# Two normalized graph layers over one 10000 x 10000 matrix: scaling y after the next sign, and adding the last sums on VectorE, four tiles at a time

## The chip, the cores and the metric

One Trainium2 chip, of which the program uses one core. The metric is the device time of one execution in microseconds (us). The core's engines are TensorE (PE, its weight loads are PEld), VectorE (DVE), ScalarE (ACT), GpSimd (POOL) and SyncE (SP); each works through its own instructions in order, and they wait for each other by semaphores.

## What is computed

The reference, cut to what matters (N = 10000 rows, 128 features, everything float32):

```
x = layernorm(x + relu(adj @ (item @ W_item.T + b_item) + x @ W_user.T + b_user))
d = sum(adj, axis=1) ** -0.5
x = layernorm(x + relu((d[:, None] * adj * d[None, :]) @ x @ W))
```

`adj` is 10000 x 10000 float32 (400 MB) and nearly empty: each entry off the diagonal is nonzero with probability 0.0002, some two or three to a row, and the diagonal is filled. layernorm subtracts the mean of a row and divides by sqrt(variance + 1e-5).

## The kernel before

The rows are worked in 79 tiles of 128 (tile 78 has 16 rows). **The stream.** SP loads each row tile of `adj` in four pieces of 128 x 2500 into a ring of seven. Iteration i runs the stages of several tiles at once: ACT takes the sign of tile i's four pieces (`sign`, L912), PE folds the signs into bit masks (L673), DVE finds the nonzero positions (`find`, `entries`), GpSimd gathers the values and the item rows (L607, L611), PE multiplies them (`aggregate`, L701), and ends layer 1 for tile i-5: `residual` on DVE (to L1195), `sq` on ACT (L974), `norm` on DVE in iteration i+1 (L1201). So x1, layer 1's result, stands in `xall`. PE then makes x1 @ W (`multiply_W1`, L744), ACT scales it by d into y (`scale_y`, L926), keeps it in `zacc`, and sends it to `y_scratch` in HBM (`store_y`, L921). ACT does that for tile i-6, after the fourth sign of iteration i and before `sq`.

**Layer 2** needs for each row tile the y rows of its nonzero columns. The nonzeros of a tile are split by column into five bands. Bands 0 to 3 hold two tiles in one list of 128 (a "chunk": 64 rows for the even tile, 64 for the odd one); band 4, the lowest columns, has a chunk for each tile. There are 239 chunks. For each of them GpSimd gathers 128 rows of y (`gather_y`, L577) into one of eight buffers `Gy`, DVE builds a 128 x 128 table of positions and values (`scatter2`, L1227), and PE multiplies the two (`product`, L754). 168 chunks are done "early", four to an iteration, while the stream still runs or drains: a chunk may be gathered seven iterations after its band's last y tile and its lists are there, its products go to PSUM one iteration later (`sum_chunks`), and DVE adds them to `zacc` after that (`add_sums`, L1235, L1239). The iterations from 79 to 86 have no signs left and drain the stages; below they are called the drain.

**The end.** 71 chunks are left, most of bands 0 (40) and 1 (28), with 137 products. PE goes through the tiles in order: one or two products of the tile into a bank, and then `ident @ zacc` into the same bank (L819), which adds what was summed early. ACT takes relu of the bank times d (L991) into `zacc` (semaphore `s_u`), DVE adds x1 and takes mean and variance (L1341 to L1343), and in batches of four tiles ACT takes the root (L979), DVE inverts it (L1322, L1323), ACT normalizes (L985), and SP stores (L494). GpSimd's gather of a left chunk waits until the chunk eight before it has been multiplied (`s_rest`).

Of the kernel before, what the change touches and what calls it, by code (L numbers as in the profile page):

```python
# [7 lines left out]
P = 128  # L8
# [4 lines left out]
ALU = mybir.AluOpType  # L13
# [19 lines left out]
OB = 4  # L33
FLAG_AT = 8
# [4 lines left out]
def gnn_kernel(nc, x, adj, item, W_item, b_item, W_user, b_user, W1, out):  # L39
# [33 lines left out]
    STAGES = 8  # L73
# [72 lines left out]
    order += number(range(NT), [u for u in units if u not in order])  # L146
    assert len(order) == len(units)
    rest_of = [in_turn(t, range(NEARLY, len(order))) for t in range(NT)]
# [10 lines left out]

    def last_use(c):  # L160
        return tiles_of(order[c])[-1]
# [8 lines left out]
    with ExitStack() as ctx:  # L170
# [34 lines left out]
        std2, rstd2, nmr2 = [after_stream(NT) for n in range(3)]  # L205
        M2late = [after_stream(P) for c in range(NEARLY, len(order))]

# [71 lines left out]
        stats = sb("stats", [P, 6])  # L279
        sq = [sb(f"sq{b}", [P, 2]) for b in range(2)]  # L280
# [13 lines left out]
        psL2 = [bank[n][:, 0:D] for n in (7, 0, 1, 6)]  # L294
# [45 lines left out]
        s_M2late = sem("late_scatter_ready")  # L340
        s_half = sem("lower_halves_multiplied")
# [101 lines left out]

        batches = [list(range(b, min(b + OB, NFULL))) for b in range(0, NFULL, OB)] + [[NT - 1]]
        NSTORED = 16 * len(batches)
# [8 lines left out]
        def _(sp):  # L454
# [33 lines left out]
            done = 0  # L488
            for batch in batches:
                done += len(batch)  # L490
                sp.wait_ge(s_o, done)
                t0, n = batch[0], len(batch)
                if t0 < NFULL:
                    sp.dma_start(out[t0 * P:(t0 + n) * P, :].rearrange("(b p) d -> p b d", p=P),  # L494
                                 zacc[:, t0:t0 + n, :]).then_inc(s_ost, 16)
                else:
                    sp.dma_start(out[rows(t0), :], zacc[0:REST, t0, :]).then_inc(s_ost, 16)
# [32 lines left out]
        def _(pool):  # L530
# [34 lines left out]
            def gather_y(c):  # L565
                b, n = order[c]
                known = min((LAST_TILE[b] + 1) * P, N)
                if c - GRING >= NEARLY:
                    pool.wait_ge(s_rest, last_use(c - GRING) + 1)
                else:  # L570
                    pool.wait_ge(s_L2, max(c - (GRING - 1), 0))
# [5 lines left out]
                pool.indirect_dma_start(G2[c % GRING][:, :], None, y_dram[0:known, :],  # L577
                                        bass.IndirectOffsetOnAxis(ap=index, axis=0),
                                        bounds_check=known - 1, oob_is_err=False).then_inc(s_G2[c % GRING], 16)
# [43 lines left out]

            wait_stored(NT - 1)
            for c in range(NEARLY, len(order)):
                gather_y(c)
# [30 lines left out]
        def _(pe):  # L657
# [88 lines left out]
            def product(into, c, t, tables, first, last):  # L746
# [5 lines left out]
                pe.wait_ge(s_G2[c % GRING], 16 * (c // GRING + 1))  # L752
                h = half(order[c][0], t)
                return nc.tensor.matmul(into, tables[h, :], G2[c % GRING][h, :], start=first, stop=last)  # L754
# [51 lines left out]
            pe.wait_ge(s_y, NT)  # L806
            nhalf = 0
            for t in range(NT):
                if t in bare:
                    pe.wait_ge(s_scaled, bare.index(t) + 1)  # L810
                pe.wait_ge(s_u, max(t - (len(psL2) - 1), 0))
                into = psL2[t % len(psL2)]
                ahead_of = [c for c in rest_of[t] if place(order[c][0], t) < 2]
                after = [c for c in rest_of[t] if place(order[c][0], t) == 2]
                if not ahead_of:
                    ahead_of, after = after, []
                for c in ahead_of:
                    product(into, c, t, M2late[c - NEARLY], c == ahead_of[0], False)
# [85 lines left out]
        def _(act):  # L904
# [34 lines left out]
            for i in range(ITERS):  # L939
# [6 lines left out]
                if live(i - 2):  # L946
                    own_rows(i - 2)
# [494 lines left out]
```

## Time and profile before

| | |
|---|---|
| three executions, median (lowest to highest) | 1369.79 us (1368.88 to 1373.28) |
| the profiled execution, its own time | 1371.46 us |
| its span, first to last instruction | 1369.8 us |
| PE, DVE, ACT, POOL busy | 84%, 74%, 65%, 54% of the span |
| the 16 DMA engines busy | nearly all the time up to 1120 us, about a tenth to a quarter after it |
| the part after the drain | from 1234.0 us |

Busy shares are averages over parts with different limits. The 1.7 us between the profiled execution's own time and its span lie outside all rows.

### The profile page before, as it was taken

Reading aid. Unit: us, or ns where it says so; the run is one execution under the profiler, and the core shown is the slowest. Engines: PE = TensorE matmul, PEld = TensorE weight load, DVE = VectorE, ACT = ScalarE, POOL = GpSimd, SP = SyncE. Lnnn points to the kernel's source line nnn. Section 1 sums busy time; section 2 is a strip of 40 time slices with the busy share of each in tenths; the row PEclk is TensorE's granted clock in tenths of the full one; section 3 lists DMA queues with packets and bytes.
Section 4 is the critical chain, followed back from the end, with each engine's and each line's share of the span. In section 5 each row is a group of like instructions: output and inputs, shape, how many; then the busy total and the mean of one; then the engine's idle time right before and its main releaser. Section 6 shows DMA issues by size and latency. Waiting matters only on the chain. (4 is left out here: it accounts for less than half of the span.)

```text
span 1369.8 us, 22206 instructions
## 1 busy us (share of the span) xinstructions
PE 1148.6 (84%) x5299; PEld 728.5 (53%) x5299; DVE 1011.1 (74%) x5286; ACT 893.7 (65%) x1289; POOL 742.7 (54%) x912
## 2 busy tenths in 40 slices
PE   3788888898878887788888788988888989689997
PEld 1455555555555555555555455555555556456665
DVE  3577777877777778887778877787887887646465
ACT  6677777777777767767776666776766664004444
POOL 1344444435444556764775564476767665654563
PEclk9677777767787769877888777787788775555555
DMA  9999999999999999999999999999999970011222
GB/s 383 405 411 398 394 407 400 381 387 410 403 401 409 392 381 400 385 379 396 392 381 385 368 366 362 399 402 368 373 360 370 357 228 25 25 29 46 59 63 60
DMA packets 111480, 443.10 MB, mean 323 GB/s; under 512 B 23604, under 2 KB 64108, under 8 KB 71348
## 3 DMA queue, kind: packets, MB, share of 16 engines
q1 hardware_dynamic: 66004, 410.46, 75.4%
q0 software_dynamic: 22816, 20.92, 5.3%
q10 hardware_dynamic: 22528, 10.25, 2.7%
q8 instruction: 48, 0.79, 0.2%
q14 instruction: 84, 0.69, 0.1%
HBM read 441.75 MB, written 10.24 MB: 330 GB/s over the span
## 5 line engine op out<-in xcount | busy, mean ns | idle before, releaser
L912 ACT ACTIVATE signs<-arena 128x2500 bf16<-128x2500 f32 (+1 forms) x316 | 720.5, 2280 | 55.1 <-DMA arena<-in_adj_dram 54.7
L673 PE MATMUL bank<-signs,pow 128*128 128x500 bf16 (+1 forms) x1580 | 525.1, 477 | 162.2 <-ACT signs L912 161.5
L673 PEld LDWEIGHTS bank<-signs,pow 128*128 128x128 bf16 (+1 forms) x1580 | 161.1, 115 | 387.4 <-ACT signs L912 193.8
L611 POOL DMA_INDIRECT G<-in_L_gnn_item_feat_dram,jall x237 | 238.7, 1007 | 72.3 <-issue 69.8
L607 POOL DMA_INDIRECT vraw<-in_adj_dram,vix x237 | 228.7, 965 | 75.6 <-issue 71.5
L577 POOL DMA_INDIRECT Gy<-y_scratch,jpair x160 | 160.2, 1001 | 92.7 <-issue 37.8
L601 POOL TENSOR_TENSOR vix<-rel,tile_base 128x3 uint32<-128x3 uint32 x79 | 15.1, 191 | 330.6 <-DVE vall L1171 289.9
L692 PEld LDWEIGHTS bank<-fields,steps_m 128*128 128x128 f32 x474 | 102.7, 290 | 24.2 <-issue 14.1
L936 ACT COPY aggT<-bank 128x128 f32<-128x128 f32 x79 | 20.9, 265 | 121.6 <-PE bank L721 120.3
L974 ACT ACTIVATE sq<-agg 128x2 f32<-128x2 f32 x79 | 16.1, 203 | 127.2 <-DVE agg L1195 123.1
L577 POOL DMA_INDIRECT Gy<-y_scratch,jall x79 | 79.0, 999 | 35.8 <-issue 26.3
L692 PE MATMUL bank<-fields,steps_m 128*128 128x22 f32 x474 | 90.6, 330 | 1.7 <-DVE steps_m L1104 1.7
L1099 DVE COPY fields<-bank 128x21 f32<-128x21 f32 x79 | 14.1, 179 | 104.8 <-PE bank L686 100.1
L1186 DVE SCALAR_TENSOR_TENSOR agg<-own,diag,bank 128x129 f32<-128x129 f32 x79 | 27.5, 348 | 84.0 <-PE bank L701 84.0
L754 PE MATMUL bank<-Gy,My 64*128 64x128 f32 (+1 forms) x516 | 77.5, 328 | 13.1 <-DMA Gy<-y_scratch,jpair 9.4
L701 PEld LDWEIGHTS bank<-G,M 128*128 128x128 f32 x474 | 80.0, 230 | 14.9 <-issue 5.3
L991 ACT ACTIVATE arena<-bank,scales 128x128 f32<-128x128 f32 x79 | 28.7, 364 | 79.8 <-PE bank L754 49.8
L701 PE MATMUL bank<-G,M 128*128 128x129 f32 x474 | 79.6, 313 | 0.0
L754 PEld LDWEIGHTS bank<-Gy,My 64*128 64x128 f32 (+1 forms) x516 | 58.5, 210 | 39.3 <-issue 26.0
L754 PE MATMUL bank<-Gy,arena 64*128 64x128 f32 x274 | 69.0, 491 | 3.9 <-DVE arena L1235 0.7
L926 ACT ACTIVATE arena<-bank,scales 128x128 f32<-128x128 f32 x79 | 28.3, 358 | 66.2 <-PE bank L744 66.2
L1176 DVE TENSOR_SCALAR M<-iota_e,rall,vall 128x128 f32<-128x128 f32 x237 | 68.5, 348 | 3.4 <-DVE vall L1171 0.6
(169 smaller groups left out, 2171.0 us busy)
## 6 DMA issues: line engine op xcount, KB each, us to landing
arena<-in_adj_dram SPq DMA_DIRECT2D x312, 1250.0 KB, 14.0
own<-in_L_gnn_item_feat_dram ACTq DMA_DIRECT2D x78, 64.0 KB, 9.5
y_scratch<-arena ACTq DMA_DIRECT2D x78, 64.0 KB
out_dram<-arena SPq DMA_DIRECT2D x19, 256.0 KB, 2.3
arena<-in_x_dram SPq DMA_DIRECT2D x9, 512.0 KB
vraw<-in_adj_dram,vix POOLq DMA_INDIRECT x237
G<-in_L_gnn_item_feat_dram,jall POOLq DMA_INDIRECT x237
Gy<-y_scratch,jpair POOLq DMA_INDIRECT x160, 3.0
```

What stands on the lines that cost most here:

```text
L577: pool.indirect_dma_start(G2[c % GRING][:, :], None, y_dram[0:known, :], bass.IndirectOffsetOnAxis(ap=index, axis=0), bounds_check=known - ...
L607: pool.indirect_dma_start(vraw[r][:, q:q + 1], None, adj_flat, bass.IndirectOffsetOnAxis(ap=vix[r][:, q:q + 1], axis=0)).then_inc(s_vg[r], 16)
L611: pool.indirect_dma_start(G[r][:, q, 0:D], None, item, bass.IndirectOffsetOnAxis(ap=jall[:, t * CH + q:t * CH + q + 1], axis=0), bounds_ch ...
L673: last = nc.tensor.matmul(psM[t % 2][:, 0:CW], pow2[0:n, blk, :], src[0:n, j * CW:(j + 1) * CW], start=(blk == 0), stop=(blk == NB - 1))
L692: last = nc.tensor.matmul(psF4[:, q, :], steps_m[:, q, :], fields[t % 2][:, :], start=True, stop=True)
L701: last = nc.tensor.matmul(psG, M[t % 2][:, q, :], G[r][:, q, :], start=(q == 0), stop=(q == CH - 1))
L754: return nc.tensor.matmul(into, tables[h, :], G2[c % GRING][h, :], start=first, stop=last)
L912: nc.scalar.activation(signs[k % SIGN_RING][0:n, :], piece[k % ADJ_RING][0:n, :], ACT.Sign, accum_out=sgn_all[0:n, t, p:p + 1]).then_inc(s ...
L926: nc.scalar.activation(zacc[:, t, :], psW, ACT.Copy, scale=scales[:, t, 0:1]).then_inc(s_y, 1)
L991: nc.scalar.activation(zacc[:, t, :], psL2[t % len(psL2)], ACT.Relu, scale=scales[:, t, 0:1]).then_inc(s_u, 1)
L1176: last = nc.vector.tensor_scalar(M[t % 2][:, q, :], iota_e[:, :], rall[:, c:c + 1], vall[:, c:c + 1], ALU.is_equal, ALU.mult)
L1186: nc.vector.scalar_tensor_tensor(out=agg[t % 2][:, 0:C], in0=own[r][:, :], scalar=diag[:, t:t + 1], in1=psG, op0=ALU.mult, op1=ALU.add).th ...
```

## The change

Three things are edited.

**y is scaled behind the next sign.** `scale_y` and `store_y` move from the end of iteration i (tile i-6) to behind the first sign of iteration i+1. Behind them ACT has a new step, `scale_x1`: x1 of the tile, in place in `xall`, times the root of the row's degree (1/d). The last part thus works on values that are all 1/d times as large: relu and layernorm stand a positive factor of a row if epsilon is scaled too (`epsd`). One more stage is added, so a chunk may be gathered early eight iterations after its last tile instead of seven. The order of the early chunks stays, there are again 168 of them, and each set of four comes one iteration later.

**The end works in rounds.** The 71 left chunks are sorted into 20 rounds: for each group of eight tiles its chunks of one band, then those of the next. A round's eight products go to two banks, four even tiles in one, four odd tiles in the other, each with its own quarter. PE multiplies nothing by the identity any more. DVE adds a bank to four tiles of `zacc` in one operation (`add_round`), takes relu and adds x1 for four tiles in one, and then the statistics of each tile (`statistics`, `norm2`). ACT has only the roots and the normalization left. Groups 0 to 2 have one round (band 0), groups 3 to 8 two, group 9 five, three of them for tile 78 alone.

**The gathers are split.** The 31 left chunks of bands 1 to 4 get buffers of their own (`G2late`, zeroed by DVE in four memsets of 128 x 992 in iterations 79 to 82), and are gathered first, without waiting for a buffer. The 40 of band 0 follow through the eight `Gy`, and each waits for the round of the chunk eight before it.

```diff
@@ planning
-        ready = [u for u in units if u not in order and LAST_TILE[u[0]] <= i - 7
-                 and merges[merge_of[tiles_of(u)[-1]]][1] - 1 <= i - 7]
+        ready = [u for u in units if u not in order and u[0] > 0 and LAST_TILE[u[0]] <= i - 8
+                 and merges[merge_of[tiles_of(u)[-1]]][1] - 1 <= i - 8]
@@ GpSimd, behind the early gathers
-            wait_stored(NT - 1)
-            for c in range(NEARLY, len(order)):
+            wait_stored(max(t for t in LAST_TILE if t < NT - 1))
+            pool.wait_ge(s_zlate, ZPARTS)
+            for c in others:
+                gather_y(c)
+            wait_stored(NT - 1)
+            for c in final:
                 gather_y(c)
@@ TensorE, the end
-            for t in range(NT):
...
-                ins = nc.tensor.matmul(into, ident[:, :], zacc[:, t, :], start=False, stop=not after)
...
+            for r, (g0, b, chunks) in enumerate(rounds):
+                banks = psL2[r % len(psL2)]
+                if r >= len(psL2):
+                    pe.wait_ge(s_u, adds_until[r - len(psL2)])
...
+                        ins = product(banks[t % 2][:, n * P:(n + 1) * P], c, t, M2late[c - NEARLY], True, True)
                 ins.then_inc(s_rest, 1)
@@ ScalarE
+                if live(i - 7):
+                    scale_y(i - 7)
+                    store_y(i - 7)
+                    scale_x1(i - 7)
...
-                if live(i - 6):
-                    scale_y(i - 6)
-                    store_y(i - 6)
...
-                nc.scalar.activation(zacc[:, t, :], psL2[t % len(psL2)], ACT.Relu, scale=scales[:, t, 0:1]).then_inc(s_u, 1)
@@ VectorE, the end
+            def add_round(r):
+                banks = psL2[r % len(psL2)]
+                dve.wait_ge(s_rest, r + 1)
+                dve.wait_ge(s_u, adds_until[r - 1] if r else 0)
...
+                        nc.vector.tensor_tensor(zacc[:, at, :], zacc[:, at, :],
+                                                banks[e][:, 0:n * P].rearrange("p (n d) -> p n d", d=P),
+                                                ALU.add).then_inc(s_u, 1)
...
+                link(nc.vector.scalar_tensor_tensor(out=xall[:, at, :], in0=zacc[:, at, :], scalar=0.0,
+                                                    in1=xall[:, at, :], op0=ALU.max, op1=ALU.add))
+                for n, t in enumerate(batches[b]):
+                    got = mark(nc.vector.bn_stats(stats4[n][:, :], xall[:, t, :]))
...
-                link(nc.vector.tensor_tensor(xall[:, t, :], xall[:, t, :], zacc[:, t, :], ALU.add))
-                link(nc.vector.bn_stats(stats[:, :], xall[:, t, :]))
-                nc.vector.bn_aggr(moments[:, t, :], stats[:, :]).then_inc(s_var2, 1)
```

What PE has at the start of the end. The part starts behind the last early products (`My`). Before:

```order
L754 MATMUL bank<-Gy,My 128x128 [waits y_rows_gathered7,scatter2_ready,chunks_multiplied]
L754 MATMUL bank<-Gy,arena 128x128 [waits relu2_ready,y_ready,late_scatter_ready,masks_read,y_rows_gathered0,chunks_summed]
L819 MATMUL bank<-arena,ident 128x128
L754 MATMUL bank<-Gy,arena 128x128 [waits y_rows_gathered0,late_scatter_ready,relu2_ready]
L819 MATMUL bank<-arena,ident 128x128
L754 MATMUL bank<-Gy,arena 128x128 [waits y_rows_gathered1,late_scatter_ready,relu2_ready]
```

And after:

```order
L794 MATMUL bank<-Gy,My 128x128 [waits y_rows_gathered7,scatter2_ready,chunks_multiplied]
L794 MATMUL bank<-Gy,arena 128x128 [waits variance_ready,aggregate_with_diagonal,late_scatter_ready,masks_read,y_rows_gathered0,chunks_summed]
L794 MATMUL bank<-Gy,arena 128x128 [waits y_rows_gathered0,late_scatter_ready]
L794 MATMUL bank<-Gy,arena 128x128 [waits y_rows_gathered1,late_scatter_ready] x2
L794 MATMUL bank<-Gy,arena 128x128 [waits y_rows_gathered2,late_scatter_ready] x2
L794 MATMUL bank<-Gy,arena 128x128 [waits y_rows_gathered3,late_scatter_ready] x2
```

The products by the identity between the tiles are gone, and the wait for ACT's relu (`relu2_ready`) with them.

What GpSimd's queue has behind the early gathers (`chunks_multiplied` is the wait for an early buffer, `rest_summed` that for a left chunk's). Before:

```order
L577 DMA Gy<-y_scratch,jpair 128x128 [waits chunks_multiplied,y_stored2,pair_lists_merged,y_stored1,y_stored0]
L577 DMA Gy<-y_scratch,jpair 128x128 [waits pair_lists_merged,chunks_multiplied] x7
L577 DMA Gy<-y_scratch,jpair 128x128 [waits pair_lists_merged,rest_summed] x60
L577 DMA Gy<-y_scratch,jall 128x128 [waits rest_summed]
L577 DMA Gy<-y_scratch,jpair 128x128 [waits pair_lists_merged,rest_summed] x2
```

And after:

```order
L607 DMA arena<-y_scratch,jpair 128x128 [waits late_buffers_zero,y_stored2,pair_lists_merged,y_stored1,y_stored0]
L607 DMA arena<-y_scratch,jpair 128x128 [waits pair_lists_merged] x23
L607 DMA arena<-y_scratch,jall 128x128
L607 DMA arena<-y_scratch,jpair 128x128 [waits pair_lists_merged] x6
L607 DMA Gy<-y_scratch,jpair 128x128 [waits pair_lists_merged,y_stored2,chunks_multiplied,y_stored1,y_stored0]
L607 DMA Gy<-y_scratch,jpair 128x128 [waits chunks_multiplied,pair_lists_merged] x7
L607 DMA Gy<-y_scratch,jpair 128x128 [waits rest_summed,pair_lists_merged] x32
```

The first chunk that PE multiplies in the last part was the first in this queue and is now the 32nd.

What DVE has at the start of the end, after the change (before, it had three instructions for each tile: TENSOR_TENSOR, BN_STATS, BN_AGGR):

```order
L1363 TENSOR_TENSOR arena<-arena,bank 128x4x128 [waits relu2_ready,rest_summed,own_y_scaled]
L1363 TENSOR_TENSOR arena<-arena,bank 128x4x128
L1369 SCALAR_TENSOR_TENSOR arena<-arena 128x4x128 [waits relu2_ready]
L1372 BN_STATS stats_0<-arena 128x6 [waits vector_steps]
L1372 BN_STATS stats_1<-arena 128x6
L1372 BN_STATS stats_2<-arena 128x6
L1372 BN_STATS stats_3<-arena 128x6
L1375 BN_AGGR arena<-stats_0 128x2 [waits vector_steps]
L1375 BN_AGGR arena<-stats_1 128x2 [waits vector_steps]
L1375 BN_AGGR arena<-stats_2 128x2 [waits vector_steps]
L1375 BN_AGGR arena<-stats_3 128x2 [waits vector_steps]
L1377 TENSOR_TENSOR arena<-arena 128x4 [waits vector_steps]
```

The additions are new work of DVE, and the statistics of four tiles now stand together, with no wait between the four of a kind on the data of another.

## Rows read from the trace of the kernel before

**Rows 1.** The page's part 2: granted clock and DMA share in 40 slices.

```profile
PEclk9677777767787769877888777787788775555555
DMA  9999999999999999999999999999999970011222
```

**Rows 2.** Stretches: us, busy us (count) of PE, PEld, DVE, ACT, POOL; clock, DMA share, GB/s.

```profile
877.00:890.60 13.60, 12.04 (x59) 7.47 (x58) 10.45 (x57) 10.49 (x14) 8.17 (x10) 0.75 1.02 405
...
1042.80:1058.70 15.90, 13.41 (x46) 7.84 (x47) 11.87 (x62) 10.49 (x15) 12.30 (x15) 0.57 0.98 377
```

**Rows 3.** Timeline of the end: start us, us, engine, line, what [idle before <-releaser].

```profile
1339.58 0.87 PE L754 MATMUL bank<-Gy,arena 64*128 64x128 f32 x4
1340.37 0.79 PE L819 MATMUL bank<-arena,ident 128*128 128x128 f32 x2
...
1341.22 0.86 PE L754 MATMUL bank<-Gy,arena 64*128 64x128 f32 x4
...
1342.32 1.64 ACT L985 ACTIVATE arena<-arena 128x128 f32<-128x128 f32 x4
...
1361.55 0.37 ACT L991 ACTIVATE arena<-bank,scales 128x128 f32<-128x128 f32 x1 [2.48 <-PE bank L754]
```

**Rows 4.** Timeline, PE: early products in the drain, and the first of the end.

```profile
1153.63 2.08 PE L754 MATMUL bank<-Gy,My 64*128 64x128 f32 x16
...
1234.03 0.77 PE L754 MATMUL bank<-Gy,arena 64*128 64x128 f32 x2 [0.75 <-DVE arena L1235]
```

**Rows 5.** Timeline, POOL: gathers of y in the drain.

```profile
1191.53 1.00 POOL L577 DMA_INDIRECT Gy<-y_scratch,jall  x1 [0.30 <-issue]
...
1205.99 1.00 POOL L577 DMA_INDIRECT Gy<-y_scratch,jpair  x1 [0.30 <-issue]
1210.08 0.99 POOL L577 DMA_INDIRECT Gy<-y_scratch,jall  x1 [3.09 <-PE bank L754]
...
1223.98 1.01 POOL L577 DMA_INDIRECT Gy<-y_scratch,jpair  x1 [0.30 <-issue]
1226.06 1.00 POOL L577 DMA_INDIRECT Gy<-y_scratch,jpair  x1 [1.06 <-PE bank L754]
```

**Rows 6.** DMA issues: KB each, median us from issue to landing.

```profile
Gy<-y_scratch,jpair POOLq DMA_INDIRECT x160, 3.0
```

**Rows 7.** Groups of DVE by shape, 1120 to 1370 us: count, busy us, mean ns, idle.

```profile
L1341 DVE TENSOR_TENSOR arena<-arena 128x128 f32<-128x128 f32 x79 | 23.4, 296 | 44.1 <-ACT arena L991 43.1
L1342 DVE BATCH_NORM_STATS2 stats<-arena 128x6 f32<-128x128 f32 x79 | 23.3, 295 | 2.7
L1227 DVE TENSOR_SCALAR arena<-iota_e,rpair,vpair 128x128 f32<-128x128 f32 x70 | 20.3, 355 | 0.0
L1343 DVE BATCH_NORM_AGGREGATE arena<-stats 128x2 f32<-128x6 f32 x79 | 14.4, 182 | 2.7
...
L1277 DVE TENSOR_TENSOR arena<-bank,arena 128x395 f32<-128x395 f32 x1 | 0.6, 569 | 0.0
```

**Rows 8.** Timeline, DVE: instructions that follow each other without needing each other's result.

```profile
1159.14 1.66 DVE L1239 TENSOR_TENSOR arena<-arena,bank 128x128 f32<-128x128 f32 x8
...
1180.38 0.15 DVE L1216 COPY rpair<-rall 64x2 f32<-64x2 f32 x1
1180.45 0.15 DVE L1216 COPY vpair<-vall 64x2 f32<-64x2 f32 x1
```

**Rows 9.** Timeline, ACT and PE in one iteration of the stream.

```profile
866.06 2.27 ACT L912 ACTIVATE signs<-arena 128x2500 bf16<-128x2500 f32 x1
...
870.31 2.27 PE L673 MATMUL bank<-signs,pow 128*128 128x500 bf16 x5
870.42 0.27 ACT L936 COPY aggT<-bank 128x128 f32<-128x128 f32 x1 [1.99 <-PE bank L721]
...
876.02 0.37 ACT L926 ACTIVATE arena<-bank,scales 128x128 f32<-128x128 f32 x1 [0.25 <-PE bank L744]
...
877.12 0.20 ACT L974 ACTIVATE sq<-agg 128x2 f32<-128x2 f32 x1 [0.73 <-DVE agg L1195]
```

More of the change, by code:

```diff
@@ L144, in gnn_kernel, with parts, ready_at @@
     bare = [t for t in range(NT) if t not in first_sum]
-    order += number(range(NT), [u for u in units if u not in order])
-    assert len(order) == len(units)
-    rest_of = [in_turn(t, range(NEARLY, len(order))) for t in range(NT)]
+    rounds = []
+    for g0 in range(0, NT, GROUP):
+        for b in reversed(range(NBD)):
+            left = [u for u in units if u not in order and u[0] == b and g0 <= tiles_of(u)[0] < g0 + GROUP]
+            if left:
+                rounds.append((g0, b, list(range(len(order), len(order) + len(left)))))
+                order += left
+    assert len(order) == len(units)
+    others = [c for c in range(NEARLY, len(order)) if order[c][0] > 0]
+    final = [c for c in range(NEARLY, len(order)) if order[c][0] == 0]
+    turn = {c: NEARLY + n for n, c in enumerate(final)}
+    turn.update((c, c) for c in range(NEARLY))
+    round_of = {c: r for r, (_, _, chunks) in enumerate(rounds) for c in chunks}
+    def parts(r):
+        return [sorted(t for c in rounds[r][2] for t in tiles_of(order[c]) if t % 2 == e) for e in range(2)]
+    adds_until = list(itertools.accumulate(sum(1 for p in parts(r) if p) for r in range(len(rounds))))
+    def ready_at(c):
+        return tiles_of(order[c])[-1] + 3
     def slots(i):
@@ L279, in gnn_kernel @@
         stats = sb("stats", [P, 6])
+        stats4 = [sb(f"stats4_{n}", [P, 6]) for n in range(GROUP // 2)]
         sq = [sb(f"sq{b}", [P, 2]) for b in range(2)]
@@ L488, in _ @@
             done = 0
+            out_tiles = out[0:NFULL * P, :].rearrange("(b p) d -> p b d", p=P)
             for batch in batches:
@@ L491, in _ @@
                 sp.wait_ge(s_o, done)
[L492 to L497, printed above, removed]
+                full = [t for t in batch if t < NFULL]
+                sp.dma_start(out_tiles[:, full[0]:full[-1] + 1:2, :], zacc[:, full[0]:full[-1] + 1:2, :]).then_inc(s_ost, 16)
+                if len(full) < len(batch):
+                    sp.dma_start(out[rows(NFULL), :], zacc[0:REST, NFULL, :]).then_inc(s_ost, 16)
             sp.wait_ge(s_flag, 1)
@@ L751, in product @@
                     pe.wait_ge(s_M2late, c - NEARLY + 1)
-                pe.wait_ge(s_G2[c % GRING], 16 * (c // GRING + 1))
+                if c in others:
+                    pe.wait_ge(s_G2late, 16 * len(others))
+                    gathered = G2late[c]
+                else:
+                    n = turn[c]
+                    pe.wait_ge(s_G2[n % GRING], 16 * (n // GRING + 1))
+                    gathered = G2[n % GRING]
                 h = half(order[c][0], t)
-                return nc.tensor.matmul(into, tables[h, :], G2[c % GRING][h, :], start=first, stop=last)
+                return nc.tensor.matmul(into, tables[h, :], gathered[h, :], start=first, stop=last)
             def sum_chunks(i):
@@ new lines, in norm2 @@
+            def norm2(b):
+                at = slice(batches[b][0], batches[b][-1] + 1, 2)
+                dve.wait_ge(s_std2, b + 1)
+                link(nc.vector.reciprocal(rstd2[:, at], std2[:, at]))
+                nc.vector.scalar_tensor_tensor(out=nmr2[:, at], in0=moments[:, at, 0], scalar=-1.0, in1=rstd2[:, at],
+                                               op0=ALU.mult, op1=ALU.mult).then_inc(s_n2, 1)
+            dve.wait_ge(s_acc, NSUMS)
+            for n, t in enumerate(bare):
+                scale_own(t)
@@ new lines, in _ @@
+            dve.wait_ge(s_scaled, len(bare))
+            done = 0
+            for r, (g0, b, chunks) in enumerate(rounds):
+                if r == FLAG_AT + 2:
+                    raise_flag()
+                build_ahead(rounds[min(r + 2, len(rounds) - 1)][2][-1] + 1)
+                add_round(r)
+                if b == 0:
+                    dve.wait_ge(s_u, adds_until[r])
+                    for e in range(2):
+                        statistics(2 * (g0 // GROUP) + e)
+                        if done:
+                            norm2(done - 1)
+                        done += 1
@@ L1350, in _ @@
+            norm2(done - 1)
             dve.wait_ge(s_flag, 1)
```

137 lines of the change are left out of this document (62 added, 75 removed).

## The prediction

> **What bounds the kernel now.** The slices come first: the DMA engines are busy nearly all the time for 32 of 40 slices, a tenth to a quarter after that, and PE's granted clock falls to 0.5, the lower of its two levels (1.2 GHz), in the last seven [rows 1]. So there is a stream, and an end that is not bound by transfers. The stretches then show that the stream's late iterations are not bound by transfers alone either: an iteration of 13.6 us has clock 0.75, one of 15.9 us has 0.57 with PE busy for 13.4 of it [rows 2]. The chain there is PE up to `aggregate`, then DVE's `residual`, ACT's `sq`, the next first sign, PE again.
>
> The end starts at 1234.0 us [rows 4]. Its timeline is the same pattern over and over: the two products of a tile, 0.87 us, the product with the identity, 0.79 us, and a start to start distance of 1.64 us (1339.58 to 1341.22), with PE never idle for long [rows 3]. DVE waits 44.1 us for ACT's relu in it [rows 7]. PE bounds the end, and half of PE's time there is the identity, which is what goes.
>
> **What PE needs after the change.** Eight early products of half chunks, the same form as a new round has, took 2.08 us at the low clock (16 passes) [rows 4]. 137 products are 17 times that, 36 us, where the end before took 1361.5 - 1234.0 = 127.5 us. PE is then far from the bound, and two others come to the front: GpSimd's queue and DVE.
>
> **When the first round can start.** GpSimd's gathers of y follow each other at (1205.99 - 1191.53) / 11 = 1.31 us when nothing holds them [rows 5], so this is the engine's own pace. The early sets come one iteration later, so one more set of four is gathered in the drain. Its first gather waits for the same buffer that the first left chunk waited for before, at 1226.06 [rows 5]. Then:
> - four early gathers: 1226.1 + 4 x 1.31 = 1231.3;
> - the 31 chunks with buffers of their own, which wait for nothing: + 31 x 1.31 = 1271.9;
> - the first four of band 0: the last is issued at 1271.9 + 3 x 1.31 = 1275.8, lands 3.0 us later [rows 6], and its product takes about 0.5: 1279.3 us.
>
> DVE, which finishes the early sums and the fault counts some 30 us before that, stands idle, and PE too. Before, the end began 45 us earlier. The extra early set's products and additions lie in this gap, as do DVE's remaining duties of the drain. The four memsets (992 elements; longer than the 0.57 us of 395 elements [rows 7], at about one element per ns 1.2 us each) fall into iterations in which DVE waits for PE for several us; I take 0, at most 2 us.
>
> **DVE's work from there.** Durations: 296 ns for 128 elements, 569 ns for 395 [rows 7], so 1.02 ns an element and 690 ns for the new 512. Where two instructions do not need each other's result, the next starts earlier: eight additions in 1.66 us are 0.21 us apart, two small copies 0.07 us apart at 0.15 us each [rows 8], some 0.08 us less than the duration. Per round: two additions, 0.61 + 0.69, and 0.05 for the wait, 1.35 us. Per batch of four tiles: relu and x1 0.73 with the wait for its result; four BN_STATS 3 x 0.21 + 0.29 = 0.92; four BN_AGGR, of which three start inside that, 0.36; epsilon 0.12; `norm2` 0.27; together 2.40 us. The trace has no BN_STATS behind a BN_STATS that it needn't wait for, so this spacing is bounded by 0.21 below and the full 0.295 above; BN_AGGR by 0.07 and 0.18. I take the lower ends, since additions of the same size behave so.
> - groups 0 to 2, one round each: 3 x (1.35 + 4.80) = 18.5
> - groups 3 to 8, two rounds: 6 x (2.70 + 4.80) = 45.0
> - 48 of the 71 tables can be built in the drain (six in each of eight iterations); 23 are left, at 0.28 us spacing 6.4, plus the flag 0.4
> - group 9: three rounds for tile 78 at 0.3, two full ones, seven tiles of statistics: 7.3
>
> Sum 77.6 us, or 7.8 a group, while GpSimd supplies a group each 4 x 1.31 = 5.2 us: DVE sets the pace. PE's banks (three pairs) and the eight buffers let the others run ahead. ACT has 79 x 0.41 [rows 3] and 20 roots, below 40 us, hidden. The last statistics end at 1279.3 + 77.6 = 1356.9. From the last relu to the end it was 1369.8 - 1361.55 = 8.25 us [rows 3], with seven normalizations in it; the change leaves seven there too. End: 1365.1.
>
> **The stream.** In iteration i ACT gets y, its DMA issue and `scale_x1` between the first two signs: 0.37 + 0.35 + about 0.4, and with the waits between them 1.2 us. Queued behind them are the second sign and all later ones, and PE waits for these. The rows show the room: the second sign is done at 866.06 + 2.27, PE only turns to it at 870.31, and ACT then idles 1.99 us until PE's transpose is there [rows 9]. So it is hidden. What leaves the iteration's end brings nothing: ACT's y starts at 876.02, but `sq` must wait for DVE until 877.12 with it or without it [rows 9]. What does help a little: one set of four early chunks fewer in the stream, an iteration of 15.9 us that becomes one of about 13.5 [rows 2]; 0 to 2.4 us, I take 1.2.
>
> **Sum.** 1365.1 - 1.2 = 1363.9 us of span against 1369.8, 5.9 us less. The profiled execution itself took 1371.46 and would become 1365.6; the median of the runs, 1369.79, lies 1.7 below the profiled one and becomes 1363.9.
>
> **Rivals.**
> (a) **DVE's instructions do not overlap in the new statistics.** Then a batch costs 4 x 0.295 instead of 0.92 and 4 x 0.182 instead of 0.36, 0.63 us more, 20 times 12.6; and the two additions of 20 rounds 0.08 each, 1.6. Together 14.2: 1378.1, slower than before. It decides from 0.3 us a batch on. For it: the trace never shows two such statistics back to back. Against it: the additions and copies [rows 8]. The Trainium skill, page "VectorE: DVE Perf Modes", section "The DRAIN you can't avoid", says that "the next op does not start until the 8-stage pipe empties", whatever the semaphores, which is this rival; the trace's eight additions in 1.66 us at 0.276 us each do not follow it.
> (b) **ACT's three steps do cost the stream.** In 11 of the first 32 slices the clock is 0.8 or more [rows 1]; PE is then early, and the room behind the second sign may be gone. Some 27 iterations with 0.5 us each are 13 us: 1377.
> (c) **GpSimd sets the pace**, if DVE is much cheaper than I think: last gather issued at 1271.9 + 39 x 1.31 = 1323.0, landed 1326, group 9 and the tail 15.6: 1341.6. It would need DVE below 5.2 us a group, against a sum of rows that says 7.8.
> (d) **The stream gets shorter by more than 1.2 us**, because PE's waits and with them its clock fall out better; two or three more iterations at 13.6 instead of 15.9 us are 6 us: 1358.
> (e) **The 31 gathers without a wait pile up.** The trace never has that many under way. If each took 10% longer, the first round would come 4 us later: 1368, within 0.3% of before. That the change doesn't take PE off the path at all has no support: the 79 products with the identity are gone from its queue.
>
> **Chances.** Forecast, 1356 to 1371, 0.55; (a) 0.13; (b) 0.11; (c) 0.05; (d) 0.09; (e) 0.07. 0.3%, about what a measurement of this kernel can tell from no change, is 4.1 us, so "faster" ends at 1365.7. Of the forecast's 0.55 I give 0.34 to faster, 0.19 to the same and 0.02 to slower. Faster: 0.34 + 0.05 + 0.09 = 0.48, and 0.01 of (e), 0.49. Same: 0.19 + 0.05 of (e) = 0.24. Slower: 0.02 + 0.13 + 0.11 + 0.01 = 0.27. The range runs from inside (d) to the price of (a), 1353 to 1378, and leaves out (c) and the far halves of (a) and (b), some 0.17.
>
> **What would show it.** In the profile after: a gap of about 40 us in PE and 30 us in DVE up to about 1278; 35 gathers at 1.31 us with no wait between 1226 and 1272; first 128x4x128 addition near 1279 at 0.69 us; DVE busy nearly without waits from there to 1357, 6.2 us for an early group and 7.5 to 9 for a later one; BN_STATS starts 0.21 us apart; the last load of `adj` within 3 us of before. It is wrong if BN_STATS stand 0.3 us apart, if the stream's end moves by more than 3 us, or if DVE still waits for PE or ACT inside a group.

## The result, and the profile after

| | before | after |
|---|---|---|
| median of four runs each, us | 1370.64 | 1360.29 |
| lowest to highest, us | 1368.88 to 1373.28 | 1357.41 to 1361.86 |
| ratio after/before, 95% interval | | 0.9921 [0.9896, 0.9945] |
| profiled execution: time, span, us | 1371.46, 1369.8 | 1357.41, 1355.8 |

The change makes the kernel 0.8% faster. The profiled execution of after was the fastest of its four, so its span, 14.0 us under the one before, shows more than the medians, 10.4 us. Where the rest comes from is a question of its own, below.

The slices, against [rows 1], show the same stream. The granted clock reads 5 tenths over the last six slices, where it was seven before. It isn't at the lower level throughout: from the first addition of the end to the last statistic it is 0.55 (the stretches below).

```profile
PEclk9678788887778679888888878778887876555555
DMA  9999999999999999999999999999999971011132
```

GpSimd's queue in the drain (timeline of POOL, after; columns as in [rows 5]):

```profile
1214.69 0.99 POOL L607 DMA_INDIRECT Gy<-y_scratch,jall  x1 [5.10 <-PE bank L794]
...
1220.44 0.99 POOL L607 DMA_INDIRECT Gy<-y_scratch,jall  x1 [0.85 <-PE bank L794]
...
1225.64 1.00 POOL L607 DMA_INDIRECT arena<-y_scratch,jpair  x1 [0.30 <-issue]
...
1264.65 1.00 POOL L607 DMA_INDIRECT arena<-y_scratch,jpair  x1 [0.30 <-issue]
1265.95 1.00 POOL L607 DMA_INDIRECT Gy<-y_scratch,jpair  x1 [0.30 <-issue]
...
1269.85 0.99 POOL L607 DMA_INDIRECT Gy<-y_scratch,jpair  x1 [0.30 <-issue]
```

At 1214.69 and 1220.44 the last two early sets begin. From 1225.64 the 31 chunks with buffers of their own follow each other 1.30 us apart, and only at 1265.95 does band 0, which the first round needs, get its turn. PE and DVE wait for that (timeline of both engines, after):

```profile
1268.65 0.89 PE L794 MATMUL bank<-Gy,arena 64*128 64x128 f32 x4 [34.98 <-DMA Gy<-y_scratch,jpair]
...
1273.27 1.34 PE L794 MATMUL bank<-Gy,arena 64*128 64x128 f32 x8 [1.22 <-DMA Gy<-y_scratch,jpair]
...
1274.25 1.28 DVE L1363 TENSOR_TENSOR arena<-arena,bank 128x512 f32<-128x512 f32 x2 [32.57 <-PE bank L794]
```

The numbers in brackets are the idle times: 35 us of PE, 33 us of DVE. From there DVE runs. One early group and the start of the next, and one later batch (timeline of DVE, after):

```profile
1279.83 1.28 DVE L1363 TENSOR_TENSOR arena<-arena,bank 128x512 f32<-128x512 f32 x2
...
1285.70 1.28 DVE L1363 TENSOR_TENSOR arena<-arena,bank 128x512 f32<-128x512 f32 x2
...
1328.67 0.69 DVE L1369 SCALAR_TENSOR_TENSOR arena<-arena 128x512 f32<-128x512 f32 x1
1329.39 0.87 DVE L1372 BATCH_NORM_STATS2 stats<-arena 128x6 f32<-128x128 f32 x4
1330.17 0.36 DVE L1375 BATCH_NORM_AGGREGATE arena<-stats 128x2 f32<-128x6 f32 x4
...
1347.91 0.16 DVE L1377 TENSOR_TENSOR arena<-arena 128x3 f32<-128x3 f32 x1
```

An early group takes 5.87 us, and four BN_STATS of 281 ns each lie within 0.87 us. DVE's costliest operations of the end, grouped as in [rows 7] (by shape, 1225 to 1356 us), show that among them only the first addition waited:

```profile
L1363 DVE TENSOR_TENSOR arena<-arena,bank 128x512 f32<-128x512 f32 x32 | 20.6, 682 | 33.1 <-PE bank L794 32.6
L1372 DVE BATCH_NORM_STATS2 stats<-arena 128x6 f32<-128x128 f32 x79 | 17.3, 281 | 0.7
L1369 DVE SCALAR_TENSOR_TENSOR arena<-arena 128x512 f32<-128x512 f32 x19 | 13.1, 688 | 0.3
L1375 DVE BATCH_NORM_AGGREGATE arena<-stats 128x2 f32<-128x6 f32 x79 | 7.2, 153 | 0.0
```

And the two stretches of the end (columns as in [rows 2]): in the first, from the first addition to the last statistic, DVE is busy for 70.9 of 73.8 us and PE for half; in the second, from the first of the 31 gathers to the first addition, GpSimd works throughout, while PE and DVE finish the drain, some 10 us each, and then wait.

```profile
1274.25:1348.07 73.82, 35.41 (x260) 30.57 (x257) 70.88 (x296) 31.45 (x90) 35.10 (x34) 0.55 0.27 79
1225.60:1274.25 48.65, 9.92 (x40) 7.04 (x40) 10.78 (x38) 0.00 (x0) 37.33 (x38) 0.50 0.13 30
```

Before, the same kind of stretch had PE busy all the time (1234 to 1361 us of before): 123.82 of 127 us.

```profile
1234.00:1361.00 127.00, 123.82 (x433) 84.50 (x434) 77.52 (x323) 57.92 (x169) 66.20 (x67) 0.50 0.21 58
```

### The profile page after: what moved, and what is told of

It is laid out like the page before. It is cut to its first block and busy times, and to the rows that moved or that the text cites. A ratio compares the mean times of both kernels' runs of the same rounds, so it can differ in the third digit from the quotient of the medians.

```text
span 1355.8 us, 21967 instructions
## 1 busy us (share of the span) xinstructions
PE 1036.9 (76%) x5141; PEld 666.4 (49%) x5141; DVE 1015.9 (75%) x5288; ACT 894.3 (66%) x1288; POOL 742.5 (55%) x912
## 5 line engine op out<-in xcount | busy, mean ns | idle before, releaser
L707 PE MATMUL bank<-signs,pow 128*128 128x500 bf16 (+1 forms) x1580 | 505.5, 463 | 197.6 <-ACT signs L943 194.9
L707 PEld LDWEIGHTS bank<-signs,pow 128*128 128x128 bf16 (+1 forms) x1580 | 158.2, 113 | 413.5 <-ACT signs L943 243.6
L607 POOL DMA_INDIRECT Gy<-y_scratch,jpair x130 | 131.6, 1012 | 43.8 <-issue 38.1
L726 PEld LDWEIGHTS bank<-fields,steps_m 128*128 128x128 f32 x474 | 92.7, 265 | 21.7 <-issue 10.1
L726 PE MATMUL bank<-fields,steps_m 128*128 128x22 f32 x474 | 82.7, 312 | 2.3 <-DVE steps_m L1125 2.3
L794 PE MATMUL bank<-Gy,arena 64*128 64x128 f32 x158 | 25.4, 435 | 54.2 <-DMA Gy<-y_scratch,jpair 41.4
L1132 DVE TENSOR_REDUCE low_all<-bank 128x1 f32<-128x500 f32 x79 | 53.0, 671 | 13.6 <-PE bank L707 13.6
L943 ACT ACTIVATION_READ_ACCUMULATOR signs<-arena 128x1 f32 (+1 forms) x316 | 59.2, 187 | 0.0
L1021 ACT ACTIVATE arena<-arena 128x128 f32<-128x128 f32 x79 | 32.5, 482 | 39.8 <-DVE arena L1383 39.8
```

The costliest lines, as they stand in the source:

```text
L607: pool.indirect_dma_start(into, None, y_dram[0:known, :], bass.IndirectOffsetOnAxis(ap=index, axis=0), bounds_check=known - 1, oob_is_err= ...
L707: last = nc.tensor.matmul(psM[t % 2][:, 0:CW], pow2[0:n, blk, :], src[0:n, j * CW:(j + 1) * CW], start=(blk == 0), stop=(blk == NB - 1))
L726: last = nc.tensor.matmul(psF4[:, q, :], steps_m[:, q, :], fields[t % 2][:, :], start=True, stop=True)
L794: return nc.tensor.matmul(into, tables[h, :], gathered[h, :], start=first, stop=last)
L943: nc.scalar.activation(signs[k % SIGN_RING][0:n, :], piece[k % ADJ_RING][0:n, :], ACT.Sign, accum_out=sgn_all[0:n, t, p:p + 1]).then_inc(s ...
L1021: nc.scalar.activation(zacc[:, t, :], xall[:, t, :], ACT.Identity, bias=nmr2[:, t:t + 1], scale=rstd2[:, t:t + 1]).then_inc(s_o, 1)
```

## The experiments

**How they are compared.** The time of one execution of the same kernel varies by several us, so every profile is also read from a fixed point: the last square root of the stream (ScalarE's `sq`, tile 78), after which no early tile is left to compute. All times in us. e0 to e3 ran side by side on one chip, e4 to e7 on one, e8 alone, each set with runs of the kernel before (medians 1372.75, 1372.53 and, a single run, 1375.91). e7 and e8 are single executions and are read by their profiles alone; e3 leaves the scaling of x1 out and e8 the early sums, so that their results aren't the reference's.

| run | median (runs) | ratio to before | last root at | to first late gather | to first addition | to the span's end |
|---|---|---|---|---|---|---|
| before | 1370.64 (4) | | 1218.7 | 7.4 | | 151.1 |
| after | 1360.29 (4) | 0.9921 [0.9896, 0.9945] | 1213.1 | 12.5 | 61.1 | 142.7 |
| e0 after again | 1362.73 (6) | 0.9915 [0.9883, 0.9947] | 1223.0 | 12.5 | 60.4 | 141.9 |
| e1 y back | 1360.02 (6) | 0.9921 [0.9894, 0.9949] | 1217.9 | 12.0 | 60.0 | 141.4 |
| e2 y, early sets back | 1359.35 (6) | 0.9915 [0.9888, 0.9942] | 1223.2 | 6.3 | 54.2 | 137.1 |
| e3 no x1 scaling | 1359.85 (6) | 0.9909 [0.9881, 0.9938] | 1218.0 | 12.5 | 61.3 | 142.6 |
| e4 round order | 1343.91 (4) | 0.9783 [0.9714, 0.9852] | 1218.9 | 13.2 | 28.6 | 124.0 |
| e5 e4 and e2 | 1339.03 (4) | 0.9772 [0.9706, 0.9837] | 1215.2 | 7.5 | 22.3 | 119.4 |
| e6 linked statistics | 1379.02 (10) | 1.0050 [1.0016, 1.0083] | 1220.3 | 12.5 | 60.8 | 161.6 |
| e7 band 0 twice | 1365.99 (1) | | 1219.8 | 12.5 | 61.8 | 144.5 |
| e8 before, no identity | 1342.53 (1) | | 1218.5 | 6.2 | | 122.4 |

### Was the shorter stream the change's doing? e0, e1, e3

e0 is the changed kernel, unchanged.

> The changed kernel once more, as the measure for the three runs beside it. In its profiled execution the gathers of the end began at 1225.6 us, where the one before the change, with four gathers less ahead of them, began at 1226.1: the stream was about 5.5 us shorter than the prediction had it. Theory A (chance of the granted clock in that one execution: 0.765 against 0.734): this run gives 1359 to 1362 again in the median, and its stream (the square root of the last tile) ends anywhere between 1213 and 1219 us, with the clock. Theory B (the moved y shortens the stream): the last square root lies at 1213 +- 1.5 again, whatever the clock.

Its profiled execution had the last square root almost 10 us later than the first one, with the same code and nearly the same mean clock (0.762 against 0.765). The line in after, and in e0 (timeline of ACT):

```profile
1213.12 0.20 ACT L1012 ACTIVATE sq<-agg 128x2 f32<-128x2 f32 x1 [2.62 <-DVE agg L1216]
```

```profile
1222.98 0.20 ACT L1012 ACTIVATE sq<-agg 128x2 f32<-128x2 f32 x1 [2.62 <-DVE agg L1216]
```

So a stream that is shorter by 5.6 us in one execution says nothing about the change: with the same moved y the last root lies once at 1213 and once at 1223, on either side of the 1218.7 of before. Theory B falls. Theory A's range for it, 1213 to 1219, was too narrow as well, and the median, 1362.7, lies just above its 1359 to 1362. Its "with the clock" isn't seen in the means over the span, which are nearly the same. It is seen where the two executions part, between the roots of tiles 50 and 60: 142.7 us at clock 0.83 in after, 148.6 us at 0.77 in e0 (columns as in [rows 2]; after, then e0).

```profile
802.67:945.39 142.72, 121.16 (x623) 76.93 (x623) 115.69 (x610) 107.91 (x150) 84.69 (x102) 0.83 1.00 393
```

```profile
807.39:955.99 148.60, 125.56 (x601) 79.22 (x602) 115.81 (x610) 108.04 (x150) 88.68 (x107) 0.77 0.99 382
```

From the last root to the end the two executions agree within 0.8 us.

e1 puts y and the scaling of x1 back:

```diff
-                if live(i - 7):
-                    scale_y(i - 7)
-                    store_y(i - 7)
-                    scale_x1(i - 7)
...
                 if live(i):
                     sign(i, 3)
+                if live(i - 6):
+                    scale_y(i - 6)
+                    store_y(i - 6)
+                    scale_x1(i - 6)
```

> The changed kernel with ScalarE's three steps on y and x1 (scale y, store y, scale x1) put back behind the fourth sign, one iteration earlier, where y stood before the change; early sets and the whole end stay as changed. Theory A (the placing of y is worth nothing, the shorter stream was chance): the same time as the changed kernel within 3 us (ratio to the kernel before about 0.992). Theory B (the placing is what shortened the stream by 5.5 us): 5 to 6 us slower than the changed kernel, ratio about 0.996. The rival of the prediction in which y and x1 in the new place hold up the second sign: 5 to 13 us faster than the changed kernel.

The same time: 0.9921 [0.9894, 0.9949] beside 0.9915 [0.9883, 0.9947]. The profile shows why nothing comes of it. Groups of ScalarE over the whole span (busy, mean ns, idle before), first after, then e1:

```profile
L957 ACT ACTIVATE arena<-bank,scales 128x128 f32<-128x128 f32 x79 | 27.4, 347 | 0.9 <-PE bank L778 0.9
L1012 ACT ACTIVATE sq<-agg 128x2 f32<-128x2 f32 x79 | 16.0, 203 | 198.3 <-DVE agg L1216 198.2
```

```profile
L957 ACT ACTIVATE arena<-bank,scales 128x128 f32<-128x128 f32 x79 | 28.4, 360 | 60.1 <-PE bank L778 59.8
L1012 ACT ACTIVATE sq<-agg 128x2 f32<-128x2 f32 x79 | 15.2, 192 | 61.8 <-DVE agg L1216 61.7
```

With y at the iteration's end ScalarE waits 60 us for PE's product there; with y in the new place that wait is gone, and the one for DVE's `residual` at the next instruction is longer. The root comes no earlier, as the prediction had it from [rows 9].

What the place of y does change is the granted clock: 0.746 to 0.770 in e0's six executions, mean 0.760, and 0.741 to 0.757 in e1's, mean 0.746. PE's products of the signs are shorter with it (groups of PE over the whole span, first after, then e1), and its waits for the signs longer by more than that. The higher clock buys no time here.

```profile
L707 PE MATMUL bank<-signs,pow 128*128 128x500 bf16 (+1 forms) x1580 | 505.5, 463 | 197.6 <-ACT signs L943 194.9
```

```profile
L707 PE MATMUL bank<-signs,pow 128*128 128x500 bf16 (+1 forms) x1580 | 524.0, 476 | 169.1 <-ACT signs L943 168.1
```

e3 leaves `scale_x1` out, with VectorE's wait for it.

> The changed kernel without ScalarE's scaling of x1 by 1/d (left out, with VectorE's wait for it): what is normalized at the end isn't the reference's sum. The step takes 0.40 us in each of 79 iterations. Theory A: hidden, the same time within 3 us. The rival in which ScalarE's 1.2 us between the first and the second sign goes into each iteration: a third of it is this step, so some 4 us faster (up to 13 if the step brings the iterations down from their 15.9 us to the 13.5 us ones).

Again the same, 0.9909 [0.9881, 0.9938]. ScalarE's new step is hidden, which refutes rival (b) to within the 4 us that these intervals can tell.

### What the later early sets cost: e2

```diff
-    STAGES = 9
+    STAGES = 8
...
-        ready = [u for u in units if u not in order and u[0] > 0 and LAST_TILE[u[0]] <= i - 8
-                 and merges[merge_of[tiles_of(u)[-1]]][1] - 1 <= i - 8]
+        ready = [u for u in units if u not in order and u[0] > 0 and LAST_TILE[u[0]] <= i - 7
+                 and merges[merge_of[tiles_of(u)[-1]]][1] - 1 <= i - 7]
```

e1's edit is in it too, so e1 is what it is compared with.

> As the run before (the three steps back at their old place), and the early sets of gathers back to one iteration earlier (i - 7, 8 stages), still without band 0. The drain then holds one iteration less; the last early set is issued one iteration earlier, so the late gathers should start 4 x 1.31 = 5.2 us earlier. Since the end runs from the first late gather on at a fixed length (31 gathers, then the first round of band 0), theory A and B both expect 4 to 6 us less than the run with y alone put back. If GpSimd's queue isn't what sets the start of the end, the time stays as in that run.

In the profile the expected step is there: the late gathers begin 6.3 us after the last root, not 12.0 (e1), and the end is 4.4 us shorter (137.07 against 141.44).

```profile
1224.29 0.99 POOL L607 DMA_INDIRECT Gy<-y_scratch,jall  x1 [5.10 <-PE bank L794]
...
1229.49 1.00 POOL L607 DMA_INDIRECT arena<-y_scratch,jpair  x1 [0.30 <-issue]
```

In the medians it isn't (1359.4 against 1360.0, six runs each): the runs' own spread, 8 us, is larger. That the set costs 4 to 5 us is shown at its place, not in the total. Reading from the last root also leaves out what the set, back in the stream, may cost there, for which the prediction took 1.2 us; no run here shows that.

### What bounded the end before: e8

```diff
                 for c in ahead_of:
-                    product(into, c, t, M2late[c - NEARLY], c == ahead_of[0], False)
-                ins = nc.tensor.matmul(into, ident[:, :], zacc[:, t, :], start=False, stop=not after)
+                    ins = product(into, c, t, M2late[c - NEARLY], c == ahead_of[0], not after and c == ahead_of[-1])
```

> The kernel before the change without the 79 products with the identity at the end (the sums of the early chunks are left out of the output; all waits stay). What it tells is what bounded the end before the change. Theory A (PE, by its own products: 1.64 us a tile of which 0.79 is the product with the identity; the prediction's reading): the end gets shorter until the next engine is met, which is GpSimd's queue: 71 late gathers x 1.30 = 92.5 us from 1226 on, last gather issued at 1317.8, +1.0 +3.4 +0.5, tail 8.3: span about 1331, 39 us under the span before (1369.8); from the last square root of the stream to the span's end about 112 us in place of 151. Theory B (the chain through ScalarE and VectorE, or GpSimd's ring waits, paced it, and PE was only along): from the last square root to the end 140 us or more.

The span fell to 1340.9, 28.9 under the profiled one of before, and the end from 151.1 to 122.4 us. So PE did bound the end, as the prediction read it; 79 products at 0.79 us would have been 62 us, and a little over half of that isn't gained, since another engine then sets the pace. Theory A's size was 10 us too good. GpSimd's last gather was issued at 1328.65, 104 us after the first late one (1224.70) and not 91: in the first 38 us it still waits for buffers that PE has to free, some 12 us in all, for instance (timeline of POOL, e8):

```profile
1257.02 1.00 POOL L577 DMA_INDIRECT Gy<-y_scratch,jpair  x1 [2.20 <-PE bank L754]
1258.32 1.00 POOL L577 DMA_INDIRECT Gy<-y_scratch,jpair  x1 [0.30 <-issue]
1263.04 1.00 POOL L577 DMA_INDIRECT Gy<-y_scratch,jpair  x1 [3.73 <-PE bank L754]
```

From 1263 on it runs at 1.31 us a gather without a wait. There is a lesson in the comparison: taking the 79 products away and leaving the order of the gathers gives an end of 122 us, and the change, which also takes them away but gathers 31 chunks first, one of 142. e8 leaves the additions out altogether, where the change gives them to DVE; e4, below, has them and separates the two.

### What bounds the end after: e6, e7, e4

e6 makes each statistic wait for the one before:

```diff
                 for n, t in enumerate(batches[b]):
-                    got = mark(nc.vector.bn_stats(stats4[n][:, :], xall[:, t, :]))
+                    link(nc.vector.bn_stats(stats4[n][:, :], xall[:, t, :]))
                 for n, t in enumerate(batches[b]):
-                    need(got - len(batches[b]) + 1 + n)
-                    last = mark(nc.vector.bn_aggr(moments[:, t, :], stats4[n][:, :]))
-                need(last)
+                    link(nc.vector.bn_aggr(moments[:, t, :], stats4[n][:, :]))
```

> The changed kernel with each BN_STATS and each BN_AGGR of a batch followed by a wait for its own end, as the kernel before the change had them (there 0.33 us from start to start of a BN_STATS and what follows it, 0.21 of a BN_AGGR). A batch then costs 4 x 0.33 + 4 x 0.21 = 2.16 us in place of 1.18: 20 batches, +19 us if VectorE sets the pace from the first addition to the last statistic (theory A): about 1379, slower than before the change; the prediction's rival had priced the loss of overlap at 14.2. If something else sets the pace there (GpSimd's gathers, PE's products; theory B), a part of it is hidden: under 10 us.

Measured 1379.0, ratio 1.0050 [1.0016, 1.0083], slower than before the change, with an end 19.7 us longer than e0's (161.6 against 141.9), where theory A had 19. That the median meets its 1379 so exactly is chance, as the changed kernel's own two medians are 2.4 us apart. The batch (timeline of DVE, e6):

```profile
1336.81 1.28 DVE L1372 BATCH_NORM_STATS2 stats<-arena 128x6 f32<-128x128 f32 x4
1338.12 0.83 DVE L1374 BATCH_NORM_AGGREGATE arena<-stats 128x2 f32<-128x6 f32 x4
```

1.28 and 0.83 us in place of 0.87 and 0.36. Each us of DVE's work in the end is a us of the kernel, and the whole gain of the change hangs on the statistics of four tiles being issued side by side.

e7 issues PE's 79 products of band 0 twice:

```diff
-                        ins = product(banks[t % 2][:, n * P:(n + 1) * P], c, t, M2late[c - NEARLY], True, True)
+                        for k in range(2 if b == 0 else 1):
+                            ins = product(banks[t % 2][:, n * P:(n + 1) * P], c, t, M2late[c - NEARLY], True, True)
```

> The changed kernel with each of PE's 79 products of band 0 at the end issued twice (the second overwrites the first with the same numbers): 79 x 0.26 = 20 us more work of PE. Theory A (PE lies beside VectorE now): no more than 0.5 us on the first addition, the end from the first addition to the last statistic 73 to 75 us as without. Theory B (PE still sets the pace of the end): up to 20 us more.

The 20 us were too high. From the first of the 31 gathers to the span's end PE is busy for 57.1 us instead of 45.3 (46.3 in e0), 11 to 12 us more, at a granted clock of 0.59 and not 0.53 (columns as in [rows 2]; first after, then e7):

```profile
1225.64:1355.80 130.16, 45.30 (x296) 37.58 (x296) 82.35 (x338) 34.65 (x99) 72.44 (x71) 0.53 0.22 62
```

```profile
1232.31:1364.30 131.99, 57.08 (x454) 51.53 (x454) 82.43 (x338) 34.66 (x99) 72.42 (x71) 0.59 0.22 61
```

They make the end 1.8 to 2.6 us longer (144.5 against 142.7 and 141.9): 0.7 to 1.4 us on the first addition, where 0.5 was expected, and 1.2 us in the 73.8 that follow. But for these 2 us PE is off the path.

e4 gathers the late chunks in the order of the rounds:

```diff
-            for c in others:
-                gather_y(c)
             wait_stored(NT - 1)
-            for c in final:
+            for c in range(NEARLY, len(order)):
                 gather_y(c)
...
-                    into, landed_at = G2late[c], s_G2late
+                    into, landed_at = G2late[c], s_G2late[round_of[c]]
...
-                    pe.wait_ge(s_G2late, 16 * len(others))
+                    pe.wait_ge(s_G2late[round_of[c]], 16 * len(rounds[round_of[c]][2]))
```

> The changed kernel with the 71 late gathers in the order in which the rounds use them (groups of eight tiles, band 0 with its group) in place of the 31 others first; each round of the others has its own semaphore. Theory A (the end is GpSimd's 31 gathers, then VectorE's own work, with VectorE idle for 33 us in between): the first addition comes some 8.5 us after the first late gather and not 48.6 us; GpSimd's 71 gathers x 1.30 = 92.5 us are then the bound, last gather issued 91 us after the first, +1.0 +3.4 +0.5 for its products, +1.3 for its addition, two batches of statistics 4.6, tail 7.7: the span ends about 110 us after the first late gather in place of 130: 18 to 20 us faster than the changed kernel, about 1341. Theory B (GpSimd's gap is not what the end waits for, or the ring of eight buffers makes the gathers wait for VectorE instead): less than 8 us.

1343.9 us, ratio 0.9783 [0.9714, 0.9852], and the end 124.0 us, 18 under e0's. From the first late gather to the span's end it is 1342.9 - 1232.05 = 110.9 us, against 110 expected. GpSimd's last gather was issued 94.1 us after its first and not 91, and what follows it took 16.8 us and not 18.5, so that the sum fits better than its parts. Another part was missed: the first addition came 15.4 us after the first late gather and not 8.5, since DVE still had the fault counts to make. It cost nothing, as GpSimd is the bound now, and DVE waits for PE, which waits for a gather (timelines of POOL and DVE, e4):

```profile
1232.05 0.99 POOL L607 DMA_INDIRECT Gy<-y_scratch,jpair  x1 [0.93 <-PE bank L792]
```

```profile
1245.69 0.56 DVE L1299 TENSOR_REDUCE bad<-arena 128x1 f32<-128x395 f32 x1
...
1247.46 1.28 DVE L1361 TENSOR_TENSOR arena<-arena,bank 128x512 f32<-128x512 f32 x2
...
1329.90 1.15 DVE L1361 TENSOR_TENSOR arena<-arena,bank 128x512 f32<-128x512 f32 x2 [2.80 <-PE bank L792]
```

### The version that beats both: e5

e4's edit and e2's together.

> The run before together with y, x1 and the early sets put back one iteration (in the profiles of the first four runs the late gathers then began 6.3 us after the last square root of the stream, not 12.0 to 12.6). Theory A: both gains add, 18 to 20 us for the order and 4 to 6 for the drain: about 1336, some 2.5% under the kernel before the change. If the drain's 5 us are lost in the chance of the stream again, no difference to the run before.

1339.0 us, ratio 0.9772 [0.9706, 0.9837], end 119.4 us. In the profile both gains are there, and of the drain's 5.7 us 4.6 reach the end. The medians, 1339.0 and 1343.9, have runs that overlap (1335.9 to 1341.9 and 1335.9 to 1345.0), so that e5 beats e4 rests on the profile. Both clearly beat the kernel before and the changed one.

## Why the prediction came out as it did

Predicted were 1363.9 us, measured 1360.3. Its steps, with times from the last square root (predicted from 1218.7, measured in after and e0):

- **PE bounds the end before**: held. e8 shortened the end by 28.7 us.
- **PE is off the path after**: held (e7; 35.4 us busy in 73.8). From the first product of the rounds on it was busy for 39.2 us (1268.6 to 1348.1), where 36 were predicted. Its gap was 35.0 us instead of about 40, as PE multiplies each chunk when it lands and not the four together.
- **The extra early set and the 31 gathers**: held closely. First of the 31 at +12.6 predicted, +12.5 measured; first gather of band 0 at +53.2 and +52.8; first addition at +60.6 and +61.1, +60.4. From issue to the product it was 3.4 us (1269.85 to 1273.27) for 3.0.
- **DVE's work**: 77.6 us predicted, 73.8 measured, the largest error of a term in the end. An early group took 5.87 us and not 6.15, one with two rounds and no tables 7.26 (1291.86 to 1299.12) and not 7.50. The rounds were right, the batch was 2.27 and not 2.40: from the first BN_STATS to the first BN_AGGR it took 0.78 us (1329.39 to 1330.17) in place of 0.92, as the first BN_AGGR starts 0.09 us before the last BN_STATS ends, and each BN_STATS was shorter too, 281 ns for 295. Twenty batches make 2.6 of the 3.8. The 23 tables were 23, at 0.26 us in place of 0.28.
- **The tail**: 7.7 us (1348.07 to 1355.8) for 8.25.
- **The stream**: -1.2 us predicted, -5.6 in the one profile. e0, with +4.3 against before for the same code, shows that neither number can be read off one execution. What the medians' gain leaves for the stream, 10.4 - 8.4 = 2.0 us here and 10.0 - 9.2 = 0.8 us in e0, is near the predicted 1.2, but the intervals are 4 us wide to each side: no run here tells the stream of after from that of before. The prediction's test "wrong if the stream's end moves by more than 3 us" was a bad test, because the stream moves by 10 us without any change.

Sum of the end: 146.4 us predicted, 142.7 and 141.9 measured, 151.1 before. The end alone gives 8.4 to 9.2 us; the medians differ by 10.4 and 10.0. The 5.9 us forecast were too few because DVE was priced 3.8 us too dear, and the tail 0.5.

**The rivals.** (a), no overlap of the statistics, would have turned the sign, and e6 shows that it was the right one to fear: 19 to 20 us, more than the 14.2 that I had worked out, since a linked BN_STATS starts 0.33 us after the one before it, later than its 0.295 us of duration, and the batch without links is shorter than I had it. The trace of after refutes it: four of 281 ns in 0.87 us. The Trainium skill, page "VectorE: DVE Perf Modes", section "The DRAIN you can't avoid", has the next instruction start only when the pipe is empty, and adds in the same paragraph that one which isn't held starts earlier; the prediction quoted the first part alone. This case's trace goes with the addition: 0.2 us from start to start of instructions of 0.28, and only the explicit wait of e6 brings the 0.33. (b), ScalarE's steps cost the stream, is refuted by e1 and e3 (of the slices that it counts, ten and not 11 have a clock of 0.8 or more). (c), GpSimd as the bound, did not come: DVE's 5.87 us a group still stand above the 5.2 of four gathers; it does come in e4, where GpSimd must issue 71 gathers beside DVE's work. (d), a stream shorter by 6 us, is what the one profile seemed to show, and was chance. (e), the 31 gathers piling up, did not happen: 1.30 us apart to the last.

What stays open: why the stream of one and the same kernel ends at 1213 in one execution and at 1223 in another. The two run alike within 5 us up to the root of tile 50 (802.7 and 807.4) and are 10.6 us apart at tile 60 (945.4 and 956.0), with the lower granted clock in the longer one. The lists of executions say the same: in each of ten sets of four to thirteen executions of one kernel the longer ones have the lower mean clock (correlation -0.35 to -0.86). Whether the clock makes them longer, or both come from something else, no run here shows.

## What to carry to other kernels

When work leaves the bounding engine, price the two engines next in line and the order of their queues: here 79 products off PE's path were worth 29 us by themselves, and the 31 gathers put ahead of those that the first round needs cost 18 again, as VectorE stood idle for 33 us beside them. Gather in the order of use. Read a change at its place, from a fixed point of the program: the end was the same within 0.8 us in two executions whose totals differed by 9. And small instructions of VectorE that don't need each other should be issued side by side, as linking them cost more than the whole change gave.

## What the runs showed of the hardware

- The 31 gathers of y sent without a wait left GpSimd 1.30 us apart (1225.64 to 1264.65 in after), most of them beside an idle VectorE. Beside a busy one (e4) the 71 took 1.34 us each on average: most still 1.30, one in ten 1.6 to 1.8.
- BN_STATS of 128 elements took 281 ns side by side and 294 ns linked; BN_AGGR 153 and 182 ns.
- The same program, with nearly the same mean granted clock (0.765 and 0.762), had its stream end 9.9 us apart in two executions. In the ten tiles in which they part, the clock was 0.83 in the shorter and 0.77 in the longer.
- With y scaled behind the first sign the mean granted clock was 0.760 (e0), with y behind the fourth 0.746 (e1), and the time the same.
- With PE's products of band 0 doubled (e7) the granted clock from the first of the 31 gathers to the span's end was 0.59, where it was 0.53 without (after and e0), and PE's busy time grew by 11 to 12 us.
